# Matmuls of constants added on TensorE: behind gated attention, behind the router's logits, behind the ranks, and in and behind the inverse

## Chip, cores and metric

One NeuronCore of a Trainium2 chip runs the whole program. The metric is device microseconds of that core; the number compared is the median of several executions, lower being better.

## What is computed

Two decoder layers on x of 8 batches x 256 tokens x 256 channels in float32, six residual sub-layers in all: linear attention, causal cross attention over a context, a low-rank feed-forward part, causal linear attention, gated attention (an mLSTM form with decays), and a mixture of 14 experts. The change touches the seam between the last two. The last, cut to what matters:

```
x = h.reshape(B*S, D)                       # 2048 normalised tokens
probs = softmax(x @ gate_w.T)               # 14 experts
top2_p, top2_i = top_k(probs, 2)
w = top2_p / max(top2_p.sum(-1), 1e-10)
hh = gelu(einsum('nd,edf->nef', x, w1) + b1)
all_out = einsum('nef,efd->ned', hh, w2) + b2
result = clip(x + w[:,0]*all_out[n, top2_i[:,0]] + w[:,1]*all_out[n, top2_i[:,1]], -100, 100)
```

The kernel computes only the two chosen experts of each token, by sorting the 4096 choices into tiles of 128 rows that belong to one expert.

## The kernel before, in words

The program is written by hand, engine by engine: each stage is a function that gives one instruction stream for each of TensorE (PE), VectorE (DVE), ScalarE (ACT), GpSimd (POOL) and SyncE (SP, the queue of most DMAs). The streams are ordered by semaphores alone; an engine executes its own stream in the order in which it is written. Nothing is scheduled automatically. Stages follow each other on every engine without a barrier, except in two places; one is the seam between gated attention and the experts, where every engine drains, adds to one semaphore (L2647) and waits until all five have done so.

**End of gated attention** (`gated_attention`). TensorE's last work is `turn_o` of batch 7 (L1904): four transposes of the attention's output. Behind it ACT copies, squares, and DVE and POOL normalise the last two batches, and DVE does the statistics of the next stage's layer norm for two batches (`norm_ahead`). TensorE has nothing to do in that time and waits at the barrier.

**Experts** (`experts`). The steps that matter here, in order:

1. *Logits.* For each of 8 batches TensorE turns the normalised tokens (`turn`, four transposes through `turn_over`, L357), ACT copies them out of PSUM (L2405), and TensorE multiplies them with the router's weights (`logits`, L2321: four float32 matmuls with only 16 columns each). ACT normalises the following batches (L2398), POOL computes their scale and shift (L282 to L287), DVE their statistics (L237 to L244) and copies the logits (L2443).
2. *Routing.* DVE alone: softmax, the two largest, one-hot picks (L2456 to L2483).
3. *Ranks.* TensorE counts, by 17 matmuls in bf16 with triangular and all-ones matrices (L2331 to L2336), how many earlier tokens chose the same expert.
4. *Slots.* DVE alone turns counts into a tile and a place for each choice (L2490 to L2509).
5. *Inverse.* In four groups of eight token tiles, DVE writes one-hot matrices of places and tiles (L2517 to L2521), and TensorE multiplies them into one PSUM bank (L2344, eight float32 matmuls with 90 columns a group), so that each slot finds its token and weight. DVE may write group g only when TensorE is through with group g-2 (two buffers, `s_found`).
6. *Expert loop.* DVE reads the result (L2529 to L2532), POOL gathers the tokens' rows by indirect DMA (L2584), and for each of 45 tiles TensorE turns the rows (L2356), computes the hidden layer (`hidden`, L2366, eight matmuls of 128 columns) and the output (`output`, L2376, four of 256 columns).

TensorE executes a float32 matmul as two instructions, so the profile counts 16 for the 8 of `hidden`, 64 for the 32 of the inverse, 8 for the 4 of `output`; a transpose is one instruction.

The weights of the experts are fetched on SP's queue during steps 1 to 4. The expert loop waits for them (`s_w`).

Of the kernel before, what the change touches and what calls it, by code (L numbers as in the profile page):

```python
# [22 lines left out]
P = 128  # L23
# [14 lines left out]
def wait(eng, sem, value):  # L38

    if not (isinstance(value, int) and value <= 0):  # L40
        eng.wait_ge(sem, value)
# [39 lines left out]
def wait_once(eng, b, sem, value):  # L81

    if isinstance(b, int) and b == 0:
        eng.wait_ge(sem, value)
# [268 lines left out]
def turn_over(pe, ident, src, bank, sem):  # L353

    for c in range(NC):
        for t in range(NT):
            ins = pe.transpose(bank[:, c * S + t * P:c * S + (t + 1) * P], src[:, t, c * P:(c + 1) * P],  # L357
                               ident[:, :])
    ins.then_inc(sem, 1)

class Weights:
# [155 lines left out]
def linear_attention(c, x, w):  # L518
# [59 lines left out]
    def tensor(pe):  # L578
# [4 lines left out]
        def turn_x(b, par):  # L583
            pe.wait_ge(ln.s_xn, b + 1)
            wait(pe, s_eqT, b - 1)
            turn_over(pe, ident, ln.xn[:, par], b_turn[0], s_xT)
# [1153 lines left out]
def gated_attention(c, x, w):  # L1740
# [52 lines left out]
    def tensor(pe):  # L1793
# [65 lines left out]
        def decays(b, pair, j):  # L1859
            h = 2 * pair + j  # L1860
            if j == 0:
                wait(pe, s_dt, b * H + 2 * pair - 2)
            rows = slice(h % 4 * HD, (h % 4 + 1) * HD)
            row = h // 4 * NB + b
            one_row = sel[rows, row:row + 1] if isinstance(b, int) else sel[rows, bass.ds(row, 1)]
            pe.matmul(b_d[pair % 2][j][:, 0:3 * P], one_row.broadcast_to([HD, P]), neg_M[rows, :],
                      start=True, stop=False, skip_group_check=True)

        def mask(b, pair):
            for j in range(2):  # L1870
                diagonal = b_d[pair % 2][j][:, :].rearrange("p (a b) -> p a b", b=P)[:, 0:3:2, :]
                pe.matmul(diagonal, ident_bf[:, :], c.masked[:, :, :], start=False, stop=True,  # L1872
                          skip_group_check=True).then_inc(s_d, 1)

        def scores(b, pair, t, j):
            h = 2 * pair + j
            if t == 0 and j == 0:
                wait(pe, s_ct, b * H + 2 * pair)
            k, q = columns(b, h, t * P, (t + 1) * P)
            ins = pe.matmul(b_qk[j][:, t * S:t * S + S - t * P], k, q, start=True, stop=True)  # L1880
            if t == 1:
                ins.then_inc(s_qk, 1)

        def values(b, par, quad):
            pe.wait_ge(s_ct, b * H + 4 * quad + 4)
            if quad == 0:
                wait(pe, s_oT, b)
            for k in range(NT):
                for r in range(4):
                    h = 4 * quad + r  # L1890
                    p = ct[:, h % CT_RING, :]
                    v = v32[:, b * NT + k, h, :] if isinstance(b, int) else \
                        v32[:, bass.ds(b * NT + k, 1), h, :].rearrange("p o d -> p (o d)")
                    ins = pe.matmul(b_o[r * HD:(r + 1) * HD, quad * S + k * P:(quad + 1) * S], v,  # L1894
                                    p[:, 0:S] if k == 0 else p[:, S:3 * P], start=(k == 0), stop=(k == NT - 1),
                                    skip_group_check=True)
            ins.then_inc(s_pv, 1)
# [9 lines left out]
        def attend(pair):  # L1907
            def phase(b, par):
                following = None if isinstance(b, int) and b == NB - 1 and pair == PAIRS - 1 else \
                    (b + (pair + 1) // PAIRS, (pair + 1) % PAIRS)  # L1910
                for j in range(2):
                    scores(b, pair, 0, j)
                if following:
                    for j in range(2):
                        decays(*following, j)
                for j in range(2):
                    scores(b, pair, 1, j)
                if following:
                    mask(*following)
            return phase  # L1920
# [5 lines left out]
        for b in range(6, NB):  # L1926
            centred_values(b)
        pe.wait_ge(s_v32, NB)
        over_batches(pe, [(1, attend(0)), (2, lambda b, par: values(b, par, 1)), (1, attend(1)), (2, turn_o),
                          (1, attend(2)), (1, lambda b, par: values(b, par, 0)), (1, attend(3))], depth=NB)  # L1930

    def scalar(act):
        wait_weights(act, w, "ga")
# [256 lines left out]
def experts(c, x, w):  # L2190
# [116 lines left out]
    def tensor(pe):  # L2307
        b_x, b_l = banks[0:2], banks[2:4]

        def turn(b, par):  # L2310
            pe.wait_ge(*((s_copied, b + 1) if b < AHEAD else (ln.s_xn, b + 1)))
            wait(pe, s_xnT, b - 1)
            turn_over(pe, ident, b_.xn[:, b * NT:(b + 1) * NT], b_x[par], s_xT)

        def logits(b, par):
            wait_once(pe, b, s_small, 32)
            pe.wait_ge(s_xnT, b + 1)
            wait(pe, s_L, b - 1)
            for t in range(NT):
                for n in range(NC):  # L2320
                    ins = pe.matmul(b_l[par][:, t * GATE_COLS:(t + 1) * GATE_COLS],  # L2321
                                    b_.xnT[:, par, n, t * P:(t + 1) * P], b_.gate[:, n, :],
                                    start=(n == 0), stop=(n == NC - 1))
            ins.then_inc(s_logit, 1)

        over_batches(pe, [(0, turn), (1, logits)], depth=NB)

        pe.wait_ge(s_picks, 3)
        rank = banks[4][:, 0:TT * E]  # L2330
        pe.matmul(rank, tri_bf[:, :], wide(picks_bf), start=True, stop=False, skip_group_check=True)  # L2331
        for t in range(TT - 1):
            n = TT - 1 - t
            pe.matmul(rank[:, (t + 1) * E:], ones_bf[:, :], picks_bf[:, t:t + 1, :].broadcast_to([P, n, E]),
                      start=False, stop=(t == TT - 2), skip_group_check=True)
        pe.matmul(banks[5][:, 0:TT * E], ones_bf[:, :], wide(picks_bf), start=True, stop=True).then_inc(s_rank, 1)  # L2336

        found = banks[3][:, 0:2 * TILES]
        for g in range(4):  # L2340
            pe.wait_ge(s_place, g + 1)
            pe.wait_ge(s_where, g + 1)
            for t in range(HALF):
                ins = pe.matmul(found, b_.at_place[:, g % 2, t, :], b_.where[:, g % 2, t].rearrange("p c j -> p (c j)"),  # L2344
                                start=(g == 0 and t == 0), stop=(g == 3 and t == HALF - 1))
            ins.then_inc(s_found, 1)

        pe.wait_ge(s_w, 16)
        b_x, b_h, b_o = banks[0:2], banks[2:4], banks[4:6]

        def turn_rows(j, ring):
            par = ring % 2
            pe.wait_ge(s_rows[ring], (j - ring) * (16 // ROWS_RING) + 16)
            wait(pe, s_xsT, j - 1)
            for n in range(NC):
                ins = pe.transpose(b_x[par][:, n * P:(n + 1) * P], b_.rows[:, ring, n * P:(n + 1) * P], ident[:, :])  # L2356
            ins.then_inc(s_T, 1)

        def hidden(j, ring):
            par = ring % 2  # L2360
            pe.wait_ge(s_xsT, j + 1)
            pe.wait_ge(s_w1s, j + 1)
            wait(pe, s_g, j - 1)
            for f in range(NFF):
                for n in range(NC):
                    ins = pe.matmul(b_h[par][:, f * P:(f + 1) * P], b_.w1s[:, par, n, f * P:(f + 1) * P], b_.xsT[:, par, n, :],  # L2366
                                    start=(n == 0), stop=(n == NC - 1))
            ins.then_inc(s_h, 1)

        def output(j, ring):  # L2370
            par = ring % 2
            e = expert_of(pe, j)
            pe.wait_ge(s_g, j + 1)
            wait(pe, s_sum, j - 1)
            for f in range(NFF):
                ins = pe.matmul(b_o[par][:, 0:D], b_.hT[:, par, f, :], w2[:, bass.ds(e, 1), f, :].rearrange("p a d -> p (a d)"),  # L2376
                                start=(f == 0), stop=(f == NFF - 1))
            ins.then_inc(s_o, 1)

        pe.wait_ge(s_exp, 1)  # L2380
        pe.wait_ge(s_w, 64)
        over_batches(pe, [(0, turn_rows), (1, hidden), (2, output)], depth=4, n=TILES, group=ROWS_RING)

    def expert_of(eng, j):

        at = bass.ds(j, 1) if not isinstance(j, int) else slice(j, j + 1)
        return eng.value_load(exp_i[0:1, at], min_val=0, max_val=E - 1)
# [323 lines left out]
```

## Time and profile before

| | |
|---|---|
| median of 3 runs | 769.28 us (768.96 to 769.55) |
| the profiled execution's own time | 768.14 us |
| its span, first to last instruction | 766.4 us |
| mean granted TensorE clock | 0.916 |
| busy: PE, DVE, ACT, POOL | 83%, 63%, 46%, 35% |
| chain that ended last: PE, DVE, ACT, DMA, POOL | 55%, 13%, 3%, 2%, 2% |
| DMA: mean over the span | 75 GB/s |

### The profile page before, as it was taken

Reading aid. Unit: us, or ns where it says so; the run is one execution under the profiler, and the core shown is the slowest. Engines: PE = TensorE matmul, PEld = TensorE weight load, DVE = VectorE, ACT = ScalarE, POOL = GpSimd, SP = SyncE. Lnnn points to the kernel's source line nnn. Section 1 sums busy time; section 2 is a strip of 40 time slices with the busy share of each in tenths; the row PEclk is TensorE's granted clock in tenths of the full one; section 3 lists DMA queues with packets and bytes.
Section 4 is the critical chain, followed back from the end, with each engine's and each line's share of the span. In section 5 each row is a group of like instructions: output and inputs, shape, how many; then the busy total and the mean of one; then the engine's idle time right before and its main releaser. Section 6 shows DMA issues by size and latency. Waiting matters only on the chain.

```text
span 766.4 us, 16281 instructions
## 1 busy us (share of the span) xinstructions
PE 639.8 (83%) x4865; PEld 503.8 (66%) x4866; DVE 484.1 (63%) x1638; ACT 348.7 (46%) x874; POOL 265.4 (35%) x362
## 2 busy tenths in 40 slices
PE   7798986799999997997879788736479999999960
PEld 5566674577777755666646555536468999999950
DVE  5888874677777754536773478874844555555536
ACT  2444351366666665553236588733004444444420
POOL 4412221223333243312123034461024555555523
PEclk9999997799999999999999999955559999999995
DMA  8600039666665104200000000029701221112218
GB/s 273 137 4 1 0 49 117 84 86 84 83 83 80 14 3 165 111 1 22 21 15 1 1 2 2 1 73 379 250 28 52 63 71 63 60 58 64 61 44 296
DMA packets 49527, 57.52 MB, mean 75 GB/s; under 512 B 10022, under 2 KB 40171, under 8 KB 49338
## 3 DMA queue, kind: packets, MB, share of 16 engines
q1 hardware_dynamic: 43226, 44.37, 25.8%
q0 software_dynamic: 5088, 10.30, 4.6%
q10 hardware_dynamic: 1152, 2.10, 0.7%
q8 instruction: 30, 0.49, 0.3%
q14 instruction: 31, 0.25, 0.1%
HBM read 34.44 MB, written 10.09 MB: 58 GB/s over the span
## 4 chain that ended last, share of the span: by engine, by line
PE 55%; DVE 13%; issue 7%; ACT 3%; DMA 2%; POOL 2%; POOLq 0%; DVEq 0%; SPq 0%; ACTq 0%
PE bank L2366 10%; PE bank L2376 10%; PE bank L1880 3%; PE bank L1485 2%; PE bank L2344 2%; PE bank L357 2%; PE bank L1109 2%; PE bank L1016 2%; PE bank L2321 2%; PE bank L1894 2%; PE bank L1035 2%; PE bank L1003 2%; PE bank L1495 1%; DVE work L2058 1%; PE bank L1088 1%
## 5 line engine op out<-in xcount | busy, mean ns | idle before, releaser
L2423 ACT ACTIVATE work<-bank,early 128x128 f32<-128x128 f32 x180 | 51.3, 368 | 94.9 <-PE bank L2366 94.9
L2366 PE MATMUL bank<-early 128*128 128x128 f32 x720 | 89.5, 279 | 0.0
L2366 PEld LDWEIGHTS bank<-early 128*128 128x128 f32 x720 | 85.7, 195 | 0.1
L2376 PE MATMUL bank<-work 128*128 x360 | 85.1, 380 | 0.7 <-ACT work L2423 0.7
L2593 POOL DMA_INDIRECT results<-work x45 | 50.5, 1122 | 63.5 <-DVE work L2551 63.5
L1198 ACT ACTIVATE work<-bank 128x384 f32<-128x384 f32 x128 | 59.5, 489 | 26.4 <-PE bank L1093 25.6
L2376 PEld LDWEIGHTS bank<-work 128*128 128x128 f32 x360 | 65.1, 191 | 7.8 <-issue 0.9
L2584 POOL DMA_INDIRECT early<-normalised,work x45 | 44.4, 986 | 60.2 <-DVE work L2532 40.0
L1296 DVE CUSTOM_DVE_ANT_0 work<-bank,causal 128x128 f32<-128x128 f32 x128 | 36.5, 285 | 31.0 <-PE bank L1076 29.7
L1298 DVE CUSTOM_DVE_ANT_0 work<-bank,causal 128x256 f32<-128x256 f32 x128 | 53.7, 420 | 0.2 <-issue 0.2
L2538 DVE COPY early<-work 128x1024 f32 x45 | 31.5, 700 | 30.9 <-PE bank L2366 19.3
L1978 ACT ACTIVATE work<-bank,work 128x256 f32<-128x256 f32 (+1 forms) x128 | 43.2, 420 | 12.3 <-PE bank L1872 12.3
L2546 DVE TENSOR_TENSOR early<-bank,early 128x256 f32<-128x256 f32 x45 | 19.1, 425 | 45.8 <-PE bank L2376 45.8
L275 POOL TENSOR_TENSOR work<-work,minus_half 128x2 f32<-128x2 f32 x26 | 18.5, 715 | 84.2 <-DVE work L244 84.2
L357 PE MATMUL bank<-ident,work 128*128 128x128 f32 x224 | 35.8, 287 | 10.7 <-ACT work L332 5.0
L2058 DVE SCALAR_TENSOR_TENSOR work<-bank,work 128x384 f32<-128x384 f32 x64 | 32.7, 552 | 18.5 <-PE bank L1880 18.1
L237 DVE BATCH_NORM_STATS2 work<-x 128x6 f32<-128x256 f32 (+1 forms) x96 | 35.7, 413 | 6.2 <-ACT work L332 4.0
L1880 PE MATMUL bank<-work,early 32*128 32x256 f32 (+1 forms) x256 | 30.2, 354 | 11.2 <-DVE work L2058 10.1
L357 PEld LDWEIGHTS bank<-ident,work 128*128 128x128 f32 x224 | 26.1, 145 | 18.9 <-issue 11.8
L2160 POOL TENSOR_TENSOR work<-work,minus_half 128x16 f32<-128x16 f32 x8 | 24.1, 3009 | 41.2 <-DVE work L2087 41.1
L1360 POOL TENSOR_TENSOR work<-work 128x512 bf16<-128x512 f32 x16 | 18.6, 1161 | 51.7 <-ACT work L1169 51.7
L256 DVE TENSOR_SCALAR work<-x,work 128x256 f32<-128x256 f32 (+1 forms) x52 | 27.1, 563 | 14.8 <-POOL work L275 14.7
(329 smaller groups left out, 1586.8 us busy)
## 6 DMA issues: line engine op xcount, KB each, us to landing
work<-work SPq DMA_DIRECT2D x96, 128.0 KB, 4.8
work<-in_L_ffn_w SPq DMA_DIRECT2D x2, 3584.0 KB, 30.4
work<-in_L_ffn_w SPq DMA_DIRECT2D x1, 5120.0 KB, 17.3
work<-results SPq DMA_DIRECT2D x8, 512.0 KB, 7.2
early<-in_ctx_T SPq DMA_DIRECT2D x2, 1024.0 KB, 11.2
work<-in_L_ffn_w SPq DMA_DIRECT2D x1, 2048.0 KB, 11.9
normalised<-early ACTq DMA_DIRECT2D x8, 256.0 KB, 6.5
out<-x SPq DMA_DIRECT2D x8, 256.0 KB, 2.8
```

What stands on the lines that cost most here:

```text
L357: ins = pe.transpose(bank[:, c * S + t * P:c * S + (t + 1) * P], src[:, t, c * P:(c + 1) * P], ident[:, :])
L1198: act.activation(pt[:, n % PT_RING, :], b_st[i % 2][:, 0:3 * P], ACT.Exp, scale=SCALE).then_inc(s_exp, 1)
L1296: dve.tensor_tensor_reduce(out=junk[:, i % 2, 0:P], in0=bank[:, 0:P], in1=c.causal[:, 0:P], scale=1.0, scalar=0.0, op0=ALU.mult, op1=ALU.m ...
L1298: dve.tensor_tensor_reduce(out=junk[:, i % 2, P:3 * P], in0=bank[:, P:3 * P], in1=c.causal[:, P:3 * P], scale=1.0, scalar=NEG, op0=ALU.mul ...
L1880: ins = pe.matmul(b_qk[j][:, t * S:t * S + S - t * P], k, q, start=True, stop=True)
L1978: ins = act.activation(slot[:, cols], bank[:, cols], ACT.Exp, bias=bias)
L2058: dve.scalar_tensor_tensor(out=ct[:, h % CT_RING, :], in0=b_qk[j][:, 0:3 * P], scalar=SCALE, in1=dt[:, h % DT_RING, :], op0=ALU.mult, op1= ...
L2366: ins = pe.matmul(b_h[par][:, f * P:(f + 1) * P], b_.w1s[:, par, n, f * P:(f + 1) * P], b_.xsT[:, par, n, :], start=(n == 0), stop=(n == N ...
L2376: ins = pe.matmul(b_o[par][:, 0:D], b_.hT[:, par, f, :], w2[:, bass.ds(e, 1), f, :].rearrange("p a d -> p (a d)"), start=(f == 0), stop=(f ...
L2423: ins = act.activation(b_.hT[:, par, f, :], banks[2 + par][:, f * P:(f + 1) * P], ACT.Gelu, bias=b_.b1T[:, bass.ds(e, 1), f])
L2584: pool.indirect_dma_start(b_.rows[:, j % ROWS_RING, :], None, xd, bass.IndirectOffsetOnAxis(ap=b_.token[:, j:j + 1], axis=0)).then_inc(s_r ...
L2593: pool.indirect_dma_start(ys, bass.IndirectOffsetOnAxis(ap=b_.dest[:, j:j + 1], axis=0), b_.res[:, j % 2], None, bounds_check=2 * N_TOK - ...
```

## The change

A helper, `keep_going`, issues n float32 matmuls of the identity (stationary) with the first 256 columns of the causal mask (moving). Both are constants that exist already. The result goes to PSUM bank 7 and is never read; no semaphore is waited for or raised. It is called in seven places of TensorE's stream: 20 behind the last transposes of gated attention, 15 behind the logits, 14 behind the ranks, one behind each of the four groups of the inverse, and 8 more behind the last group, 61 in all. Nothing else moves, and the other four engines' streams are the same as before.

```diff
+def keep_going(pe, c, n):
+
+    for _ in range(n):
+        pe.matmul(c.banks[7][:, 0:2 * P], c.ident[:, :], c.causal[:, 0:2 * P], start=True, stop=True)
...
         over_batches(pe, [(1, attend(0)), (2, lambda b, par: values(b, par, 1)), (1, attend(1)), (2, turn_o),
                           (1, attend(2)), (1, lambda b, par: values(b, par, 0)), (1, attend(3))], depth=NB)
+        keep_going(pe, c, 20)
...
         over_batches(pe, [(0, turn), (1, logits)], depth=NB)
-
+        keep_going(pe, c, 15)
 
         pe.wait_ge(s_picks, 3)
...
         pe.matmul(banks[5][:, 0:TT * E], ones_bf[:, :], wide(picks_bf), start=True, stop=True).then_inc(s_rank, 1)
 
 
+        keep_going(pe, c, 14)
         found = banks[3][:, 0:2 * TILES]
         for g in range(4):
...
             ins.then_inc(s_found, 1)
-
+            keep_going(pe, c, 1)
+
+        keep_going(pe, c, 8)
         pe.wait_ge(s_w, 16)
```

TensorE's order around the inverse, before: the last rank matmuls (L2334, L2336), the inverse (L2344), and the first two tiles of the expert loop (L2356 transposes, L2366 hidden).

```order
L2334 MATMUL bank<-work 128x14
L2336 MATMUL bank<-work 128x224
L2344 MATMUL bank<-work,early 128x90 x32
L2356 MATMUL bank<-ident,early 128x128 x4
L2366 MATMUL bank<-early 128x128 x8
```

And with the change; L365 is the matmul of constants, the other lines have moved down by 7 to 10.

```order
L2341 MATMUL bank<-work 128x14
L2343 MATMUL bank<-work 128x224
L365 MATMUL bank<-causal,ident 128x256 x14
L2352 MATMUL bank<-work,early 128x90 x8
L365 MATMUL bank<-causal,ident 128x256
L2352 MATMUL bank<-work,early 128x90 x8
L365 MATMUL bank<-causal,ident 128x256
L2352 MATMUL bank<-work,early 128x90 x8
L365 MATMUL bank<-causal,ident 128x256
L2352 MATMUL bank<-work,early 128x90 x8
L365 MATMUL bank<-causal,ident 128x256 x9
L2366 MATMUL bank<-ident,early 128x128 x4
L2376 MATMUL bank<-early 128x128 x8
```

The order of the real work is unchanged; the new matmuls stand between its pieces, and whatever stands behind them in TensorE's stream starts after they have been issued.

## Rows read from the trace of the kernel before

**Rows 1.** The page: the 40 slices, TensorE's granted clock in tenths.
```profile
PEclk9999997799999999999999999955559999999995
```

**Rows 2.** Windows: us, PE, PEld, DVE, ACT, POOL busy (instructions), PEclk, DMA share, GB/s.
```profile
496.00:500.00 4.00, 1.70 (x20) 0.86 (x20) 3.60 (x10) 1.19 (x2) 2.66 (x2) 0.76 0.00 0
...
516.00:520.00 4.00, 4.00 (x22) 4.00 (x21) 2.07 (x9) 1.95 (x4) 2.02 (x6) 0.50 1.02 380
...
552.00:556.00 4.00, 4.00 (x21) 4.00 (x21) 2.56 (x4) 0.00 (x0) 0.00 (x0) 0.50 0.00 0
...
568.00:572.00 4.00, 3.42 (x16) 3.02 (x17) 1.69 (x3) 0.00 (x0) 1.48 (x2) 0.50 0.36 102
572.00:576.00 4.00, 3.32 (x25) 3.13 (x24) 1.03 (x2) 2.61 (x6) 0.00 (x0) 0.85 0.00 0
```

**Rows 3.** Timeline of TensorE at the seam and in the experts: start, us, instructions [idle before].
```profile
497.76 0.85 PE L1904 MATMUL bank<-ident,work 128*128 128x128 f32 x4 [0.72 <-ACT work L1984]
510.50 1.94 PE L357 MATMUL bank<-ident,early 128*128 128x128 f32 x8 [11.90 <-ACT early L2394]
...
539.39 0.37 PE L2331 MATMUL bank<-work 128*128 128x224 bf16 x1 [8.71 <-DVE work L2483]
...
548.98 13.93 PE L2344 MATMUL bank<-work,early 128*128 128x90 f32 x64 [7.62 <-DVE work L2521]
567.89 0.66 PE L2356 MATMUL bank<-ident,early 128*128 128x128 f32 x2 [4.99 <-DMA early<-normalised,work]
```

**Rows 4.** The chain that ended last, from the barrier to the expert loop: start, us, what.
```profile
508.07 1.63 DVEq L2647
...
519.16 0.93 PE bank L357 x4
520.09 1.52 PE bank L2321 x8
...
527.45 3.24 PE bank L2321 x16
...
539.75 1.41 PE bank L2334 x15
...
569.83 3.41 PE bank L2366 x16
...
573.49 1.80 PE bank L2366 x16
...
579.96 1.73 PE bank L2376 x8
```

**Rows 5.** Timeline: one batch of the logits on ACT.
```profile
518.16 0.57 ACT L2405 ACTIVATE early<-bank 128x512 f32<-128x512 f32 x1
...
519.62 1.09 ACT L2398 ACTIVATE early<-x,work 128x256 f32<-128x256 f32 x2 [0.88 <-POOL work L287]
```

**Rows 6.** Timeline of DVE in the inverse: first writes of groups 0, 2, 3, and the end.
```profile
546.27 0.53 DVE L2517 TENSOR_TENSOR early<-work 128x360 f32<-128x360 f32 x1
...
552.70 0.53 DVE L2517 TENSOR_TENSOR early<-work 128x360 f32<-128x360 f32 x1 [1.28 <-PE bank L2344]
...
556.12 0.53 DVE L2517 TENSOR_TENSOR early<-work 128x360 f32<-128x360 f32 x1 [0.86 <-PE bank L2344]
...
562.94 0.21 DVE L2529 TENSOR_SCALAR work<-bank 128x45 int32<-128x45 f32 x1 [2.43 <-PE bank L2344]
```

**Rows 7.** Timeline of TensorE at the program's start: matmuls of a constant, then projections.
```profile
2.44 4.45 PE L581 MATMUL bank<-ident 128*128 128x128 f32 x20 [2.44 <-POOL same_head L463]
...
8.21 3.68 PE L594 MATMUL bank<-early,work 128*128 128x512 f32 x8 [0.78 <-ACT work L677]
```

**Rows 8.** Windows elsewhere, columns as in Rows 2: around another fall of the clock.
```profile
396.00:400.00 4.00, 1.85 (x13) 1.09 (x17) 3.65 (x18) 2.66 (x5) 2.03 (x6) 0.89 0.02 4
400.00:404.00 4.00, 3.28 (x32) 0.98 (x24) 2.04 (x9) 2.66 (x5) 2.89 (x11) 0.50 0.00 0
404.00:408.00 4.00, 3.71 (x40) 2.40 (x40) 1.64 (x9) 2.76 (x6) 2.43 (x9) 0.76 0.00 0
```

## The prediction

> **What bounds the kernel now.** I read the page's slices first. TensorE holds 2.4 GHz almost everywhere; the one long stretch at 1.2 GHz is four slices of 19 us, and the chain of the end runs through TensorE on both sides of it [rows 1]. The windows of 4 us place it. The clock falls at about 498 us, as gated attention runs out of matmuls, and rises at about 573 us, inside the first tiles of the expert loop [rows 2]. In between TensorE is busy for whole windows at 1.2 GHz, in the logits (516 to 520) and in the inverse (552 to 556), and the clock does not rise; only the first hidden products raise it [rows 2]. The timeline of TensorE gives the idle times between its pieces: 11.90 us before the experts, 8.71 before the ranks, 7.62 before the inverse, 4.99 before the first rows are turned [rows 3]. The chain then says which pieces of TensorE's work set the end: the logits (2.45 us a batch, 0.93 of transposes and 1.52 of logits), the ranks, the inverse and the first hidden tiles [rows 4]. Between them DVE, POOL and a DMA are the chain, and TensorE's clock means nothing there. Behind 576 us the loop is TensorE's alone at 2.4 GHz, so what is won before it reaches the end one for one.
>
> **The price of one added matmul.** The output step does the same shape, four matmuls of 256 columns in 1.73 us at 2.4 GHz, so one costs 0.433 us [rows 4]. At 1.2 GHz a hidden tile (eight matmuls of 128 columns) took 3.41 us, 0.426 each; 256 columns then take 0.853 us [rows 4]. Each us that a group of them spends at 1.2 GHz therefore lengthens the group by about 0.49 us. How long would a group stay at 1.2 GHz? The first hidden tile worked about 3.5 us before the clock rose (569.6 to 573.1) [rows 2, 4]; at another fall the clock stayed low for about 6.8 us although TensorE was busy most of the time [rows 8]. I take 3.5, the row with the densest matmuls, and keep 6.8 as the bound. That constants count as work at all is shown at the start: 20 instructions on the identity took 222 ns each, the pace of 1.2 GHz, and the projections behind them, 512 columns in some 0.44 us each, the pace of 2.4 GHz [rows 7].
>
> **Part by part.**
> - *20 behind gated attention.* TensorE's last transposes end at 498.6, the barrier opens at 509.7 when DVE has drained [rows 3, 4]. The 20 take 8.7 us at full clock, 10.4 with 3.5 us at half: 509.0, covered by DVE's layer norm. With 6.8 us at half 12.0, so 0.9 us late. I take 0.
> - *The logits.* The clock stands at 2.4 GHz when they begin, some 1.5 us after the last constant. Whether it holds is the open question, because no constants stand inside. If it falls at once, nothing is won. If it holds for all 8 batches, TensorE stops being the bound and ACT, with 1.09 + 0.57 us a batch and waits for POOL between, paces them at about 2.0 us [rows 5]: 8 x 0.45 = 3.6 us won. For a fall speaks that the same instructions ran gapless from 510.5 to 530.7 without raising the clock [rows 2, 3], and that at full clock they will leave gaps. The skill's page "TensorE: Matmul & The Clock Gate", in the part on transposes on TensorE, says that a transpose does not count as activity the way a matmul does; by it the term is 0, and the windows at 0.50 agree. Near the end at which nothing is won, I take two batches at full clock, 0.9 us.
> - *15 behind the logits.* They start as the logits end and must be through when DVE has the picks, 8.71 us later [rows 3]. At full clock 6.5 us, with 3.5 us at half 8.2: covered by DVE's routing. With 6.8 us at half 9.8, 1.1 us late. I take 0.
> - *The ranks.* The 15 matmuls in the middle take 1.41 us at half clock [rows 4], the one before 0.37. At 2.4 GHz half of the 1.41 goes, with a little of the rest: 0.8 us. None if the clock is low, at most 1.0.
> - *14 behind the ranks.* 6.1 us against DVE's 7.62 [rows 3]. Full clock from the 15 before; if 3.5 us were at half, 7.8, 0.2 us late. I take 0, bound 1.8.
> - *The inverse.* At half clock TensorE takes 13.93 us for four groups, 3.48 each, and DVE waits for it 1.28 and 0.86 us [rows 3, 6]. At full clock a group of 16 instructions takes about 1.8 us, as the hidden tile of 16 does with the same weight loads [rows 4]. Then DVE is the pace, 2.6 us a group (546.27 to TensorE's start at 548.98, less the handover) [rows 3, 6]: the fourth group is ready at 546.3 + 4 x 2.57 = 556.6, TensorE ends it at 558.6, and DVE reads the result at 558.7 instead of 562.94: 4.2 us won. The one constant behind each group (0.43) fits the 0.8 us that TensorE then waits for DVE. Bounds: 0 at half clock, 4.4 without any handover.
> - *1 + 8 behind the inverse.* 3.9 us against the 4.99 in which DVE, POOL and the gather run [rows 3]: hidden.
> - *The first hidden tile.* 3.41 becomes 1.80, 1.6 us won [rows 4]. None if the clock falls in the wait for the rows.
> - *Weights.* They must not become the bound when all this is earlier. The DMA share is 1.02 at 516 and 0.00 at 552 [rows 2], and the expert loop will not ask before about 563. Covered.
>
> Sum: 0.9 + 0.8 + 4.2 + 1.6 = 7.5 us. The profiled execution took 768.14 us and would take 760.6; the median of the runs shown is 1.14 above it, so I forecast 769.28 - 7.5 = **761.8 us**, of which over half is the inverse.
>
> **Rivals.**
> 1. *The clock holds through the logits.* All terms, with 3.6 in place of 0.9 and the ranks at 1.0: 10.4 us, 758.9. For it: there is other low work at 2.4 GHz, and the logits follow dense constants. Against it: the 20 us at half clock. The skill's page "TensorE: Matmul & The Clock Gate", section on why this matters for your kernels, advises against idle gaps between bursts of matmuls, lest the clock drop; by that alone the logits keep it and the time is rival 1's. The trace disagrees in part: gapless work there did not bring it back [rows 2].
> 2. *The clock rises late in each group.* With 6.8 us at half [rows 8] the 15 are 1.1 late, the 14 1.8 late, the logits and ranks win nothing: 4.2 + 1.6 - 2.9 = 2.9 us, 766.4.
> 3. *Slower: the idle time behind each group loses the clock again.* The place is the 0.5 to 1.5 us between the last constant and the next real work, before the ranks, the inverse and the rows. If the clock falls there, everything real runs at half as now, and the constants stand in the way: three inside the inverse at 0.853 are 2.6 us on a chain where TensorE is the pace, and up to 1.1 behind the logits: about 3, 772.3. It decides if a gap under 1.5 us suffices. Against it: attention's last windows have gaps of 0.7 us and more, and the fall came only when hardly any matmuls were left [rows 2, 3].
> 4. *Slower by much: constants don't raise the clock,* the change not doing what it says. All 61 at 0.853: the 20 end at 515.7, 5.2 us late against 510.5, the 15 are 4.1 late, the 14 4.3, the inverse 2.6, the last nine 2.7: 18.9 us, 788. The start of the program speaks against it [rows 7].
> 5. *No change:* delays as in rival 2 eat the gains, 769.
>
> **How the numbers follow.** Forecast 0.62, rival 1 0.14, rival 2 0.11, rival 3 0.06, rival 4 0.03, no change 0.04. Faster by over 0.2% (about what a measurement of this kernel tells from no change) is the first three, 0.87; same 0.04; slower 0.09. The range takes in the first three with the bounds of the small terms: 758.3 to 766.8.
>
> **What would show it.** Right: granted clock 1.00 from the ranks to the expert loop; the inverse's TensorE stretch from first to last matmul near 9.7 us instead of 13.93, with DVE's waits of 1.28 and 0.86 gone and TensorE waiting for DVE; DVE's read of the result some 6 us earlier; the first hidden tile in 1.8 us; the ranks still released by DVE, not by the constants. The logits' transposes and matmuls mostly at 2.45 us a batch, with a low clock from 512 to 519 on. Wrong: ranks or inverse that start at once behind the constants, a clock at 0.50 anywhere from the ranks to the loop, or logits at 2.0 us a batch throughout, which is rival 1.

## The result, and the profile after

The changed kernel took 763.38 us (median of 4 runs, 761.51 to 765.05) against 769.12 us before (768.31 to 769.55): a ratio of 0.9926, 95% interval 0.9901 to 0.9951, or 5.7 us less. The forecast was 761.8, in a range of 758.3 to 766.8. The profiled execution of the change took 765.05 us, the longest of its four, with a span of 763.3 us. In the later runs a few executions took markedly longer at a lower granted clock; the medians and ranges include them, the ratios leave them out.

The page's slices of the changed kernel, TensorE's granted clock:

```profile
PEclk9999996699999999999998899985899999999985
```

Of the four slices at 0.5 [rows 1] one is left, 515 to 534 us, with an 8 on either side. The timeline of TensorE in the changed kernel shows what stands there now; L365 are the constants, two instructions each.

```profile
499.91 0.66 PE L1910 MATMUL bank<-ident,work 128*128 128x128 f32 x4 [0.72 <-ACT work L1991]
500.40 10.49 PE L365 MATMUL bank<-causal,ident 128*128 128x256 f32 x40
512.50 1.09 PE L357 MATMUL bank<-ident,early 128*128 128x128 f32 x8 [1.61 <-ACT early L2404]
514.35 1.89 PE L2328 MATMUL bank<-early 128*128 128x16 f32 x8 [0.76 <-DMA early<-in_L_ffn_b]
...
532.50 9.50 PE L365 MATMUL bank<-causal,ident 128*128 128x256 f32 x30
541.84 0.26 PE L2338 MATMUL bank<-work 128*128 128x224 bf16 x1
541.94 0.94 PE L2341 MATMUL bank<-work 128*128 128x210 bf16 x15
...
542.83 6.22 PE L365 MATMUL bank<-causal,ident 128*128 128x256 f32 x28
550.61 2.62 PE L2352 MATMUL bank<-work,early 128*128 128x90 f32 x16 [1.56 <-DVE work L2531]
...
553.94 2.53 PE L2352 MATMUL bank<-work,early 128*128 128x90 f32 x16
...
556.77 1.92 PE L2352 MATMUL bank<-work,early 128*128 128x90 f32 x16
...
566.22 0.41 PE L2366 MATMUL bank<-ident,early 128*128 128x128 f32 x2 [1.11 <-DMA early<-normalised,work]
...
567.71 1.95 PE L2376 MATMUL bank<-early 128*128 128x128 f32 x16
569.49 0.38 PE L2366 MATMUL bank<-ident,early 128*128 128x128 f32 x2
569.71 1.95 PE L2376 MATMUL bank<-early 128*128 128x128 f32 x16
```

The idle times of 11.90, 7.62 and 4.99 us [rows 3] are filled but for 1.61, 1.56 and 1.11 us. The 28 instructions behind the ranks ran at 2.4 GHz throughout (6.22 us), the 40 and the 30 partly at 1.2 GHz. The windows of the changed kernel (us, PE, PEld, DVE, ACT, POOL busy, PEclk, DMA share, GB/s) place the clock:

```profile
500.00:504.00 4.00, 4.00 (x13) 3.29 (x14) 3.30 (x10) 1.23 (x2) 3.85 (x2) 0.57 0.00 0
504.00:508.00 4.00, 4.00 (x20) 3.50 (x19) 3.69 (x14) 0.00 (x0) 3.88 (x2) 1.00 0.00 0
...
512.00:516.00 4.00, 2.74 (x16) 2.49 (x17) 2.06 (x10) 2.86 (x6) 2.68 (x9) 0.78 0.50 70
516.00:520.00 4.00, 4.00 (x22) 4.00 (x21) 2.39 (x12) 2.61 (x6) 1.12 (x3) 0.50 0.94 334
...
536.00:540.00 4.00, 4.00 (x15) 3.31 (x14) 3.69 (x10) 0.00 (x0) 0.00 (x0) 0.73 1.09 349
540.00:544.00 4.00, 4.00 (x33) 3.55 (x32) 2.67 (x11) 0.00 (x0) 0.00 (x0) 1.00 1.09 350
...
548.00:552.00 4.00, 2.44 (x17) 1.99 (x16) 3.97 (x6) 0.00 (x0) 0.00 (x0) 0.97 0.76 318
552.00:556.00 4.00, 4.00 (x22) 3.82 (x21) 3.61 (x7) 0.00 (x0) 0.00 (x0) 0.60 0.03 11
556.00:560.00 4.00, 3.94 (x32) 3.52 (x31) 3.46 (x6) 0.00 (x0) 0.00 (x0) 1.00 0.00 0
```

Four things are to be seen. The two groups that ran partly at 1.2 GHz bring the clock back, the 20 by 504, the 15 by 540. The clock does not survive the logits: it falls as the first of them begin, near 514, and stays at 0.50 through them. It is at 1.00 for the ranks. And it falls once more for a few us inside the inverse (0.60 at 552 to 556), behind the 1.56 us in which TensorE idled ahead of it.

DVE in the inverse of the changed kernel, to be set beside [rows 6]: the first writes of groups 2 and 3, and the read of the result.

```profile
553.27 0.53 DVE L2527 TENSOR_TENSOR early<-work 128x360 f32<-128x360 f32 x1 [0.21 <-PE bank L2352]
...
556.50 0.53 DVE L2527 TENSOR_TENSOR early<-work 128x360 f32<-128x360 f32 x1 [0.68 <-PE bank L2352]
...
561.24 0.20 DVE L2539 TENSOR_SCALAR work<-bank 128x45 int32<-128x45 f32 x1 [0.34 <-PE bank L2352]
```

The waits of 1.28 and 0.86 us have become 0.21 and 0.68.

One caution before the sum. In this execution attention's last transposes started at 499.91, not 497.76 [rows 3], in a stretch that the change does not touch; the clock's dips between 115 and 150 us (the seventh and eighth slice: 66 here, 77 before) and later fall differently from one execution to the next. So this profile stands 2.0 us late when the experts begin (512.50 against 510.50), and from there to the end it took 250.8 us against 255.9: 5.1 us won behind the seam, 3.1 over the whole span. For the experiments I therefore read each trace from the first matmul of the experts on, beside the medians.

### The profile page after: what moved, and what is told of

Read it like the earlier page. It is cut to its first block, busy times and chain, and to the rows that moved or that the text cites. A ratio compares the mean times of both kernels' runs of the same rounds, so it can differ in the third digit from the quotient of the medians.

```text
span 763.3 us, 16525 instructions
## 1 busy us (share of the span) xinstructions
PE 663.4 (87%) x4987; PEld 520.8 (68%) x4988; DVE 483.4 (63%) x1638; ACT 349.1 (46%) x874; POOL 264.9 (35%) x362
## 4 chain that ended last, share of the span: by engine, by line
PE 56%; DVE 12%; issue 7%; ACT 2%; DMA 2%; POOL 1%; POOLq 0%; DVEq 0%; SPq 0%; ACTq 0%
PE bank L2376 11%; PE bank L2386 10%; PE bank L1886 3%; PE bank L1491 2%; PE bank L1115 2%; PE bank L1022 2%; PE bank L2328 2%; PE bank L1900 2%; PE bank L1041 2%; PE bank L1009 2%; PE bank L357 2%; PE bank L1501 1%; PE bank L365 1%; DVE work L2065 1%; PE bank L1094 1%
## 5 line engine op out<-in xcount | busy, mean ns | idle before, releaser
L2376 PE MATMUL bank<-early 128*128 128x128 f32 x720 | 87.7, 275 | 0.0
L2376 PEld LDWEIGHTS bank<-early 128*128 128x128 f32 x720 | 84.0, 192 | 0.1
L1886 PEld LDWEIGHTS bank<-work,early 32*128 32x128 f32 x256 | 22.9, 193 | 21.1 <-DVE work L2065 18.5
```

## The experiments

Every run is timed against the kernel before on the same chip; there the kernel before scattered more than in the first four runs (763.72 to 776.42 in 33 of them), so most intervals are some 0.2 to 0.6% wide either way, and a difference of 1 us between two kernels is not settled by medians. The traces show which piece became longer or shorter, in one execution of each kernel; what one execution does, another may not (the change's two traces differ by 2.0 us in the table). The table has, for each, us from the first matmul of the experts to the end of the logits and to the start of the ranks, then the length of the ranks, of the inverse (first matmul to the end of the last), from the first hidden tile's start to the second's, and from the first matmul of the experts to the end of the span; all from the timelines. The last column is the ratio to the kernel before with its 95% interval.

| kernel | logits end | ranks start | ranks | inverse | first hidden | to the end | ratio |
|---|---|---|---|---|---|---|---|
| before | 20.2 | 28.9 | 1.98 | 13.92 | 3.71 | 255.9 | |
| the change | 20.2 | 29.3 | 1.15 | 10.58 | 2.01 | 250.8 | 0.9926 (0.9901 to 0.9951) |
| the change again | 20.2 | 28.9 | 1.15 | 9.90 | 2.01 | 248.8 | 0.9891 (0.9841 to 0.9940) |
| without the 20 | 20.3 | 29.3 | 1.15 | 9.90 | 2.01 | 249.5 | 0.9918 (0.9892 to 0.9944) |
| without the 15 | 20.2 | 28.9 | 1.98 | 9.77 | 3.63 | 252.6 | 0.9963 (0.9927 to 1.0000) |
| without 14 and 4 x 1 | 20.5 | 29.3 | 1.16 | 13.94 | 2.01 | 253.0 | 0.9967 (0.9939 to 0.9996) |
| without the 8 | 20.0 | 28.8 | 1.15 | 9.91 | 3.84 | 251.8 | 0.9949 (0.9925 to 0.9973) |
| 14 and 4 x 1 alone | 20.2 | 28.9 | 1.97 | 9.91 | 3.84 | 251.4 | 0.9959 (0.9928 to 0.9990) |
| constants in the logits | 15.7 | 24.5 | 1.16 | 10.58 | 2.00 | 245.6 | 0.9885 (0.9829 to 0.9941) |
| no 20, then 16 and 10 | 20.2 | 28.9 | 1.15 | 9.90 | 2.00 | 249.8 | 0.9913 (0.9880 to 0.9947) |
| held throughout | 15.7 | 24.4 | 1.16 | 9.91 | 2.01 | 244.8 | 0.9862 (0.9828 to 0.9896) |
| 16, none in the groups | 21.8 | 30.6 | 1.16 | 9.90 | 3.64 | 252.0 | 0.9945 (0.9919 to 0.9971) |
| 30 in place of 15 | 20.2 | 35.6 | 1.15 | 10.58 | 2.01 | 256.1 | 0.9986 (0.9956 to 1.0017) |

**Without the 20 behind attention.**

```diff
-        keep_going(pe, c, 20)
```

> The 20 matmuls of constants behind gated attention are taken out, the other 41 stay. Theory (each group pays only through the clock of the real work right behind it): the clock is low when the logits begin, as before the change. In the changed kernel's trace it was high only for the first two transposes of the logits, so little is lost: 0.2 to 0.9 us more than the changed kernel's 763.4, so 763.4 to 764.5. Rival (the groups work as a chain, the first one holding the clock for all): over 2 us lost, 765.5 or more.

761.09 us against 767.95. The logits end at 20.3 us from their start, as with the 20 (20.2) and as before the change (20.2). Neither the trace nor the ratio (0.9918; the change has 0.9926 and 0.9891) shows a loss, not even the 0.2 us that the theory left them, though the ratio alone could not tell so little; the rival, a chain held from the first group on, falls: ranks, inverse and first hidden tile are all as fast without them. The 20 bring the clock up, and it is gone when the logits' own matmuls begin.

**Without the 15 behind the logits.**

```diff
-        keep_going(pe, c, 15)
```

> The 15 behind the logits are taken out. Theory: the ranks run at 1.2 GHz again (0.8 us lost) but are released by VectorE alone (0.5 us won against the changed kernel's trace); the 14 behind them begin at 1.2 GHz and need up to 7.8 us against 7.6 us of slots, so the inverse starts 0 to 1 us late and still runs at 2.4 GHz: 763.5 to 765. Rival (the 15 are needed, since the 14 alone do not bring the clock up in time): the inverse runs at half and 3 us or more are lost, 766.5 or more.

764.06 us against 767.95. The ranks are back at 1.98 us, and the inverse takes 9.77. The windows of this kernel show the 14 alone bringing the clock up in time:

```profile
538.00:542.00 4.00, 3.96 (x23) 3.44 (x24) 2.44 (x9) 0.00 (x0) 0.00 (x0) 0.50 1.10 348
542.00:546.00 4.00, 4.00 (x16) 3.39 (x15) 3.76 (x14) 0.00 (x0) 0.00 (x0) 0.80 1.12 415
546.00:550.00 4.00, 4.00 (x27) 3.47 (x26) 3.97 (x7) 0.00 (x0) 0.00 (x0) 1.00 0.46 194
```

So the 15 are worth the ranks' 0.8 us. The rest of what this trace lost against the change (the first hidden tile at 3.63) is a fall of the clock in the wait for the rows, which the 8 did not prevent in this execution. Nothing in the trace ties that to the 15, but why it fell here is not shown.

**Without the constants before and in the inverse.**

```diff
-        keep_going(pe, c, 14)
...
-            keep_going(pe, c, 1)
```

> The 14 behind the ranks and the one behind each group of the inverse are taken out; 20, 15 and 8 stay. Theory: the clock falls in the 7.6 us of slots, the inverse runs at 1.2 GHz for its whole length as before the change, and 3.3 to 4.2 us are lost: 766.5 to 768. The 8 behind start at half and may lose part of the first hidden tile too. Rival (the gain is mostly the first hidden tile and the ranks): under 2 us lost.

766.05 us against 767.95. The timeline of TensorE and a window of this kernel show the inverse as it was [rows 3]:

```profile
549.72 13.93 PE L2351 MATMUL bank<-work,early 128*128 128x90 f32 x64 [7.62 <-DVE work L2529]
```
```profile
552.00:556.00 4.00, 4.00 (x21) 4.00 (x20) 2.71 (x5) 0.00 (x0) 0.00 (x0) 0.50 0.00 0
```

The ranks kept their gain and the first hidden tile too. The inverse is 3.4 and 4.0 us longer than in the change's two traces, as forecast, and between this trace's end (253.0) and theirs (250.8 and 248.8) lie 2.2 and 4.2 us: the largest part.

**Without the 8 behind the inverse.**

```diff
-        keep_going(pe, c, 8)
```

> The 8 behind the last group are taken out. Theory: in the 5 us until the first rows are there the clock falls in most executions, and the first hidden tile runs at 1.2 GHz: 1.0 to 1.6 us lost, 764.4 to 765. Rival (one constant behind the last group and the dense inverse hold the clock over that gap): nothing lost, 763.4.

763.85 us against 767.95. TensorE in this kernel, idle for 4.55 us and then slow:

```profile
564.99 0.66 PE L2365 MATMUL bank<-ident,early 128*128 128x128 f32 x2 [4.55 <-DMA early<-normalised,work]
...
566.72 3.62 PE L2375 MATMUL bank<-early 128*128 128x128 f32 x16
```

The first hidden tile takes its old time [rows 4]: the theory holds, 1.8 us in this row of the table.

**The change itself, again.**

> The changed kernel itself, so that the others of this call stand beside it on one chip. From the first matmul of the experts on, its first trace gave 20.2 us to the end of the logits, ranks released 0.5 us late by the constants, 10.6 us for the inverse. Expected: 5 to 7 us below the kernel before; the same logits; an inverse of 9.9 us where the clock does not fall in the 1.56 us of idle before it, 10.6 or more where it does.

759.77 us against 768.27. TensorE's first transposes of the logits in this trace, and its inverse, whose clock did not fall:

```profile
508.47 1.55 PE L357 MATMUL bank<-ident,early 128*128 128x128 f32 x8 [2.17 <-ACT early L2404]
...
546.12 1.99 PE L2352 MATMUL bank<-work,early 128*128 128x90 f32 x16 [1.56 <-DVE work L2531]
...
551.37 1.99 PE L2352 MATMUL bank<-work,early 128*128 128x90 f32 x16 [0.20 <-DVE work L2531]
...
554.03 1.99 PE L2352 MATMUL bank<-work,early 128*128 128x90 f32 x16 [0.20 <-DVE work L2531]
```

The groups take 1.99 us each, 2.66 apart, and TensorE waits for DVE: the state that the prediction described. The same 1.56 us of idle ahead of it cost the clock in the first trace and not in this one. By the ratio the kernel takes 8.4 us less than the kernel before (4.6 to 12.2); the expectation was 5 to 7, below the value and within the interval.

**The inverse's constants alone.**

```diff
-        keep_going(pe, c, 20)
...
-        keep_going(pe, c, 15)
...
-        keep_going(pe, c, 8)
```

> Only the 14 behind the ranks and the one behind each group stay; 20, 15 and 8 are out. Theory: the ranks run at 1.2 GHz (2.0 us), the 14 begin at 1.2 GHz and hold up the inverse by 0 to 1.8 us, which then takes 9.9 us; the first hidden tile runs at 1.2 GHz again. 2.5 to 4.2 us below the kernel before. Rival (a few constants right before a piece are not enough): inverse near 13.9 us and 1 to 3 us slower than before.

766.42 us against 768.27, by the ratio 3.1 us less. The 14 start at 1.2 GHz and yet the inverse begins on time (7.62 us behind the ranks) and takes 9.91. The rival falls: 14 right before the piece are enough. Ranks and first hidden tile are slow, as they must be.

**Constants inside the logits.**

```diff
-        keep_going(pe, c, 20)
+        keep_going(pe, c, 23)
...
         def logits(b, par):
+            if b == 0:
+                keep_going(pe, c, 2)
             wait_once(pe, b, s_small, 32)
...
             ins.then_inc(s_logit, 1)
+            keep_going(pe, c, 1)
```

> The logits, for which the change has nothing, get their own: 23 in place of 20 behind attention, 2 ahead of the first logits (TensorE waits there for a DMA) and 1 behind each batch's logits; 15, 14, 4 and 8 as in the change. Theory (the logits are at 1.2 GHz because nothing keeps the clock there, and at 2.4 GHz ScalarE paces them at about 2.0 us a batch): the clock stays at 1.00, the logits end 17 us after the first matmul in place of 20.2, 2.5 to 3.5 us below the changed kernel. Rival (the clock falls all the same): each batch takes 2.45 + 0.85 us, 6 us or more slower than the changed kernel.

758.21 us against 768.27. One batch on TensorE in this kernel:

```profile
516.30 0.66 PE L357 MATMUL bank<-ident,early 128*128 128x128 f32 x4
516.79 1.06 PE L2330 MATMUL bank<-early 128*128 128x16 f32 x8
517.70 0.68 PE L365 MATMUL bank<-causal,ident 128*128 128x256 f32 x2
518.21 0.60 PE L357 MATMUL bank<-ident,early 128*128 128x128 f32 x4
```

The window around it:

```profile
516.00:520.00 4.00, 3.92 (x30) 3.27 (x28) 2.62 (x12) 3.23 (x7) 2.35 (x7) 1.00 1.04 400
```

A batch takes 1.9 us in place of 2.45, though one more matmul stands in it; the logits end 4.4 us earlier, more than the 3.2 expected. The clock stood at 1.00 throughout the logits, as the theory has it, and the rival falls. Which of the additions held it is not shown: the 23 shorten TensorE's wait ahead of the logits (0.85 us in place of 1.61), the 2 fill its wait for the bias, and one stands behind each batch; no run has one of them alone. ScalarE paces the batches at a little under the 2.0 us assumed, waiting 0.88 and 0.65 us for POOL before every other one. Against the change on the same chip the trace is 3.2 us shorter (245.6 against 248.8), within the 2.5 to 3.5 expected; the times do not show it, since by the ratios (0.9885 and 0.9891) only 0.5 us lie between the two kernels, with intervals of some 4 us either way. The inverse in this trace took 10.58 again, with the same 1.56 us of idle ahead of it.

**No 20, and 16 and 10.**

```diff
-        keep_going(pe, c, 20)
...
-        keep_going(pe, c, 14)
+        keep_going(pe, c, 16)
...
-        keep_going(pe, c, 8)
+        keep_going(pe, c, 10)
```

> The 20 are out (they won nothing in the run without them), and the idle time left behind two groups is filled: 16 in place of 14, 10 in place of 8. Theory: the clock no longer falls before the inverse or before the first rows; the inverse takes 9.9 us and the first hidden tile 2.0 us in every trace; 0 to 1 us below the changed kernel. Rival (the two more are late and cost their 0.43 us each): 0.5 to 1.7 us above it.

761.94 us against 768.27. Inverse 9.90, first hidden tile 2.00, nothing late. That it holds in every execution, one trace cannot show. In time the expectation was missed: the kernel was to be 0 to 1 us below the change, and on the same chip it stands 1.7 us above it by the ratios (0.9913 and 0.9891), where the rival had put it, and 1.0 us in the traces. The intervals overlap, and the rival's reason, constants that are late, is not in the trace.

**Held throughout.** The run with constants in the logits, and 18, 16 and 10 in place of 15, 14 and 8.

```diff
-        keep_going(pe, c, 15)
+        keep_going(pe, c, 18)
...
-        keep_going(pe, c, 14)
+        keep_going(pe, c, 16)
...
-        keep_going(pe, c, 8)
+        keep_going(pe, c, 10)
```

> The run with constants inside the logits, and the idle time left behind the groups filled: 18 in place of 15 behind the logits, 16 in place of 14 behind the ranks, 10 in place of 8 behind the inverse. Theory (the clock falls only where TensorE idles on): the clock stays at 1.00 from the logits to the expert loop; from the first matmul of the experts on, logits end at 15.7 us, ranks released by VectorE at 24.4, the inverse takes 9.9 us and not the 10.6 of the run before, its result is read at 43.1: 0.7 us below that run, 10 to 12 us below the kernel before. Rival (one group runs late): ranks or inverse start straight behind the constants and the gain is gone.

757.07 us against 766.97: ratio 0.9862 (0.9828 to 0.9896), the best of all, by the ratio 10.6 us less. Its windows from the first logits to the expert loop:

```profile
512.00:516.00 4.00, 4.00 (x34) 3.61 (x33) 2.62 (x12) 3.12 (x7) 1.97 (x7) 1.00 0.85 268
...
520.00:524.00 4.00, 3.92 (x31) 3.35 (x30) 0.37 (x2) 3.37 (x7) 1.04 (x3) 1.00 1.07 394
...
532.00:536.00 4.00, 3.57 (x29) 2.92 (x29) 3.09 (x12) 0.00 (x0) 0.00 (x0) 1.00 1.10 348
...
548.00:552.00 4.00, 3.64 (x29) 3.30 (x29) 3.86 (x7) 0.00 (x0) 0.00 (x0) 1.00 0.11 44
...
560.00:564.00 4.00, 3.31 (x30) 3.12 (x28) 1.12 (x3) 2.55 (x6) 0.00 (x0) 1.00 0.12 33
```

The clock is at 1.00 in all of them; every piece is as expected to 0.1 us (15.7, 24.4, 9.91, result read at 43.1). The intervals of this kernel and of the first four runs of the change just do not overlap; against the change again, on another chip, they do.

**None inside the groups of the inverse, 16 before it.**

```diff
-        keep_going(pe, c, 14)
+        keep_going(pe, c, 16)
...
-            keep_going(pe, c, 1)
```

> The single constants behind the four groups of the inverse are out, and 16 in place of 14 stand ahead of it, so that it begins at 2.4 GHz without a gap. Theory (TensorE is busy about 1.8 of 2.6 us of each group with real matmuls, and in the loops elsewhere such a share kept the clock): it stays high, the inverse takes 9.8 us, nothing lost against the changed kernel. Rival (the single constants are what holds the clock there): it falls inside the inverse, which takes over 11 us.

762.81 us against 766.97. The groups on TensorE:

```profile
549.63 1.99 PE L2352 MATMUL bank<-work,early 128*128 128x90 f32 x16 [0.70 <-DVE work L2530]
552.22 1.99 PE L2352 MATMUL bank<-work,early 128*128 128x90 f32 x16 [0.60 <-DVE work L2530]
554.88 1.99 PE L2352 MATMUL bank<-work,early 128*128 128x90 f32 x16 [0.67 <-DVE work L2530]
```

9.90 us with idle time of 0.6 to 0.7 us ahead of each group: in this trace the single constants buy nothing inside the inverse. Where the kernel lost against the change (first hidden tile 3.64, logits 1.7 us later) other things happened: with one constant fewer, TensorE idled 1.48 us for the rows and the clock fell; and the first logits waited 2.43 us for the DMA of a bias.

**30 in place of 15.**

```diff
-        keep_going(pe, c, 15)
+        keep_going(pe, c, 30)
```

> The price of a group that does not fit: 30 in place of 15 behind the logits. Theory: 13.0 us at 2.4 GHz and 14.7 with 3.5 us at half speed, against VectorE's 8.7 us; the ranks start 4.5 to 6.5 us after VectorE has the picks, released by the constants, and the whole is 4.5 to 6.5 us slower than the changed kernel, near no gain over the kernel before. Rival (constants give way, or cost less than 0.43 us each): under 3 us slower.

768.68 us against 766.97. TensorE in this kernel:

```profile
532.74 15.68 PE L365 MATMUL bank<-causal,ident 128*128 128x256 f32 x60
548.26 0.26 PE L2338 MATMUL bank<-work 128*128 128x224 bf16 x1
```

The ranks start 6.7 us after DVE has the picks (35.6 against 28.9), straight behind the constants, a little more than the bound of 6.5, since about 5 us of the group were at 1.2 GHz (15.68 us for what takes 13.0 at full clock). Constants do not give way: what does not fit into the idle time is paid in full, and here it eats the whole gain (ratio 0.9986, 0.9956 to 1.0017). The trace ends 5.3 us later than the change's first, whose inverse took the same 10.58 (256.1 against 250.8), within the 4.5 to 6.5 expected.

## Why the prediction was right

Its mechanism is shown: with a group taken out, the piece behind it goes back to its old time (ranks without the 15, inverse without the 14 and the four single ones, first hidden tile without the 8), and the other pieces keep their gain, but for one: the first hidden tile was slow without the 15 too, with the 8 in place. Term by term:

- *The 20* end before the barrier opens, as forecast, and win nothing.
- *The logits, 0.9 us forecast:* 0.0 in both traces of the change. This is the step that failed. I let two batches run at full clock; the first transposes did (1.09 us for eight, 1.94 before [rows 3]), but the logits behind them then had to wait for the DMA of a bias, 514.35 in the trace, and the clock fell just there. That wait is not what it takes: in the second trace, behind 2.17 us of idle, the clock had fallen among the eight transposes (1.55 us), before the wait. In neither trace of the change did the full clock last to the logits' own matmuls. The right value was the lower end.
- *The 15, forecast 0 late:* 0.5 us late in the first trace (ranks straight behind them), under 0.1 in the second (ranks at 28.9, as before). In the first they stayed at 1.2 GHz from 532.5 to about 538 us (0.73 in the window 536 to 540), 5.6 us, between the 3.5 taken and the bound of 6.8.
- *The ranks, 0.8:* 0.83 (1.98 to 1.15).
- *The 14, forecast 0 late:* never late in a trace of the change.
- *The inverse, 4.2:* 4.0 where the clock held (13.92 to 9.90), 3.3 where it fell inside (10.58). The forecast had no such fall in its likeliest case; rival 3 had the place right, the idle time behind the 14, and the price wrong: 0.7 us, not 3, since the clock was back at 1.00 from 556 us on.
- *The first hidden tile, 1.6:* 1.7 (3.71 to 2.01).

In the profiled execution 0 - 0.5 + 0.8 + 3.3 + 1.7 = 5.3 us, and 5.1 were measured behind the seam; in the second trace 0.8 + 4.0 + 1.7 = 6.5, and 7.1 measured, some tenths of it in waits for the rows and in the tail. By the times it was 5.7 us in the first runs and 8.4 on another chip. The forecast of 7.5 is thus too high by the logits' 0.9 and, in some executions, by 0.5 to 1.2 us for a late group and a fall in the inverse. Rival 1 (the clock holds through the logits) did not come about, but the run with constants there shows that its price was too low: 4.4 us, not 3.6. Rival 2 came about in part (0.5 us of its 1.1 for the 15). Rival 4 falls with every window at 1.00 behind constants.

Two of the signs by which the prediction would know itself wrong stood in the first trace: ranks that start at once behind the constants, and a clock of 0.50 for a few us between the ranks and the loop, inside the inverse. In the second trace the clock stayed at 1.00 from the ranks to the loop. So the likeliest case came about whole, apart from the logits, in one trace and in part in the other.

That constants raise the clock the prediction read from the pace at the program's start [rows 7]. The granted clock does not bear this out, since it reads 0.9 or more there from the first slice on [rows 1]; the change's own windows do, with nothing but constants on TensorE (0.57 from 500 to 504, 1.00 from 504 to 508).

The Trainium skill, page "TensorE: Matmul & The Clock Gate", section on why this matters for your kernels, advises against idle gaps between bursts of matmuls. The trace agrees behind the groups: the clock fell behind 1.56 us of idle in the first trace of the change and behind 4.55 without the 8, though not behind the same 1.56 us in the second trace of the change. The advice does not cover the logits, which ran without a gap and stayed at 0.50, in the changed kernel as before [rows 2].

## What to carry to other kernels

Where TensorE waits for other engines between short pieces of work that are themselves on the chain, matmuls of constants in the waiting time can buy the piece behind them its full clock; read from the trace which pieces are on the chain and how long each wait is, and let the constants fill the wait to within a few tenths of a us, since an overhang is paid in full and a remainder of 1 to 2 us can lose the clock again. Look also inside pieces that keep TensorE busy and yet stand at half clock; here the logits had more to give (4.4 us) than the inverse (4.0). A group whose clock is lost before the next real work, as that of the 20, can be left out.

## What the runs showed that I had not expected

- Work without a gap stayed at 1.2 GHz: TensorE was busy throughout the logits at 0.50 (516 to 532 us in the changed kernel), and with more constants ahead of them and one behind each batch the same logits ran at 1.00. No run has these logits begin at 1.00 without constants between the batches, so whether they would hold the clock by themselves is open.
- The clock can fall although constants are already running: in the changed kernel they started at 500.40, and the mean of 0.57 over 500 to 504 means that the fall came about 0.2 us later. By the window that begins at 504 they had brought it back.
- The same idle time ahead of the inverse, 1.56 us, cost the clock in three traces (the change, constants in the logits, 30 in place of 15; inverse 10.58 us each) and not in three others (the change again, without the 20, without the 8; 9.90 us). Where only 0.7 us were left (16 before the inverse, in three kernels) it did not fall. It was no clearer ahead of the rows: a wait of 1.03 us lost the clock in one trace (without the 15), and waits of 1.04 to 1.16 us did not in five others. What decides between them is open; no run varied it alone.
